# Four transformer blocks on eight cores: turned maxima through TensorE and ScalarE, freer PSUM banks, direct cross outputs

## The edit

- The ring of banks of every kind of product is widened: dense products may take any of the eight banks (before four or six), scores and transposed scores any of four pairs (before two and three), outputs of the cross-attentions any bank (before one per stream).
- `turn_max` starts with a product of the identity and the spread queries and accumulates the turned maxima onto it in PSUM; ScalarE copies the sum to the spread queries (`q_shifted`). The addition on VectorE (`q_max`) is gone.
- In `L0c`, `L1c` and `L2c` both outputs are scaled straight from PSUM by VectorE. Before, one of each two was first copied by ScalarE and scaled by GpSimd.
- The durations of the planner's model are revised, and `ORDER` is a new one for every kind of step.

```diff
-RINGS = {"dense": DENSE_BANKS, "first": DENSE_BANKS + SECOND_BANKS + PV_BANKS, "spread pairs": SPREAD_BANKS, "late": DENSE_BANKS + SECOND_BANKS,
-         "pairs": PAIR_BANKS, "any pairs": PAIR_BANKS + SECOND_BANKS[:1], "two pairs": SECOND_BANKS[:1] + PAIR_BANKS, "second": SECOND_BANKS, "last": LAST_BANKS, "pv0": PV_BANKS[:1], "pv1": PV_BANKS[1:]}
+RINGS = {"first": DENSE_BANKS + SECOND_BANKS + PV_BANKS, "late": SECOND_BANKS + DENSE_BANKS + PV_BANKS,
+         "pairs": PAIR_BANKS + SECOND_BANKS[:1] + PV_BANKS[1:], "last": LAST_BANKS + DENSE_BANKS + PV_BANKS[:1],
+         "pv": PV_BANKS + SECOND_BANKS + DENSE_BANKS, "pv0": PV_BANKS, "two pairs": PAIR_BANKS + SECOND_BANKS[:1] + PV_BANKS[1:]}
...
-    return "late" if name in LATE else "dense"
+    return "late"
...
+MAX_BY_SCALAR = {"L0s": (0, 1, 2, 3), "L1s": (0, 1, 2, 3)}
...
-def direct(g):
+DIRECT = ("L0c", "L1c", "L2c",)
+
+def direct(a, g):
 
-    return g == GROUPS // PAIR - 1
+    return a in DIRECT or g == GROUPS // PAIR - 1
...
 # TensorE, turn_max
+                        added = by_scalar(*args)
+                        if added:
+                            nc.tensor.matmul(bank((kind, args)), ident_bf[:, :], spread[a, "q"][:, g, :, S * s:S * s + S],
+                                             start=True, stop=False)
                         for b in range(PAIR):
                             for u in range(TILES):
                                 i = nc.tensor.matmul(bank((kind, args))[:, S * b + 128 * u:S * b + 128 * u + 128],
                                                      max_cols[:, turn_before(args)[0], u, b, :], ident_bf[:, :],
-                                                     start=True, stop=True)
+                                                     start=not added, stop=not added or (b, u) == (PAIR - 1, TILES - 1))
...
 # ScalarE
+                    elif kind == "q_shifted":
+                        a, s, g = args
+                        act.wait_ge(*at("max_turned", args))
+                        nc.scalar.activation(spread[a, "q"][:, g, :, S * s:S * s + S],
+                                             bank(("turn_max", args)).rearrange("p (b t) -> p b t", t=S),
+                                             ACT.Copy).then_inc(*mark("q_shifted", args))
```

More of the change, by code:

```diff
@@ L155, in cross_moved, with by_scalar, shift_kind @@
     return "cross_moved" if (u, n) in CROSS_MOVED else "turned_cross"
+def by_scalar(a, s, g):
+    return g in MAX_BY_SCALAR[a]
+def shift_kind(a, s, g):
+    return "q_shifted" if by_scalar(a, s, g) else "q_max"
+MAX_BY_SCALAR = {"L0s": (0, 1, 2, 3), "L1s": (0, 1, 2, 3)}
 def late(kind, name):
     return name in LATE or name == "L3s" and kind in ("project", "project_n", "x_add", "int_out", "pv_bank")
-def direct(g):
-    return g == GROUPS // PAIR - 1
+DIRECT = ("L0c", "L1c", "L2c",)
+def direct(a, g):
+    return a in DIRECT or g == GROUPS // PAIR - 1
 class Step:
@@ L179 @@
 TAKES = {
-    "tensor": {"to_v": 0.445, "down": 0.435, "project": 0.435, "project_n": 0.435, "center_vectors": 0.2, "turn_max": 0.23, "spread": 0.655, "score": 0.22, "score_t": 0.32,
-               "times_v": 0.47, "x_times_v": 0.47, "x_score": 0.6, "x_turn": 0.13, "x_score_t": 1.2, "context_k": 0.18, "context_v": 0.22, "fold_bias": 0.2,
-               "int_score": 0.25, "turn_probs": 0.45, "int_times_v": 0.42, "cross_score": 0.14,
+    "tensor": {"to_v": 0.445, "down": 0.435, "project": 0.435, "project_n": 0.435, "center_vectors": 0.2, "turn_max": 0.23, "spread": 0.655, "score": 0.22, "score_t": 0.225,
+               "times_v": 0.46, "x_times_v": 0.47, "x_score": 0.6, "x_turn": 0.13, "x_score_t": 1.2, "context_k": 0.22, "context_v": 0.22, "fold_bias": 0.2,
+               "int_score": 0.25, "turn_probs": 0.45, "int_times_v": 0.46, "cross_score": 0.14,
@@ L183 @@
                "turn_cross": 0.45, "cross_times_v": 0.14},
[L184 to L191, removed]
+    "vector": {"normalise": 0.85, "weight_mean": 0.39, "vectors_centred": 0.12, "row_max": 1.137, "mask_q": 0.196, "identity": 0.16, "out_sums": 0.336, "out_scale": 0.34, "max_hi": 0.09, "max_mid": 0.2, "q_max": 0.613, "centred_copy": 0.4, "fold_bias": 0.13, "x_q": 0.73, "x_max": 0.74, "x_hi": 0.2, "x_mid": 0.2, "x_rows": 0.36, "values": 0.53,
+               "context_v": 0.3, "integers": 1.05, "context_integers": 0.6, "int_max": 1.135, "int_moved": 0.61, "cross_moved": 0.6,
+               "int_bias": 0.13, "int_sum": 0.35, "cross_max": 0.65, "cross_sum": 0.1,
+               "cross_probs": 0.55, "x_moved": 0.607, "part_rest": 0.34, "part_lo": 0.333, "x_add": 0.395, "ff_add": 0.4, "gated": 0.4, "hidden": 0.4},
@@ new lines @@
+    "scalar": {"q_shifted": 0.49, "rstd": 0.83, "exp": 0.92, "out_reciprocals": 0.765, "x_exp": 0.92,
+               "int_exp": 0.76, "turned_probs": 0.57, "cross_exp": 1.58, "turned_cross": 0.9,
+               "context_k": 0.2, "spread_k": 0.58, "spread_q": 0.49, "part_hi": 0.28, "part_mid": 0.306, "square": 0.36, "out_copy": 0.3},
+    "gpsimd": {"clear_x_columns": 0.8, "weight_centred": 1.2, "fold_weight": 0.6, "clear_values": 2.4, "context_blocks": 1.2, "out_scale": 0.7, "mask_q": 0.4, "mask_k": 2.3, "int_bias": 0.2, "int_round": 0.67, "cross_round": 1.27},
@@ L197 @@
 ORDER = {
[L198 to L253, removed]
@@ L294 @@
-    "int_out": (1070, 1163, 1213, 1245),
-    "cross_score": (1152, 1167, 1134, 1141, 1183, 1188, 1190, 1208),
-    "cross_max": (1153, 1168, 1135, 1161, 1186, 1192, 1203, 1209),
-    "cross_exp": (1165, 1176, 1150, 1179, 1187, 1193, 1204, 1210),
-    "cross_sum": (1166, 1185, 1169, 1191, 1201, 1205, 1220, 1225),
-    "cross_round": (1178, 1189, 1170, 1195, 1202, 1206, 1229, 1236),
-    "cross_probs": (1184, 1194, 1196, 1199, 1219, 1221, 1235, 1237),
-    "turn_cross": (1197, 1200, 1222, 1238),
@@ L302 @@
-    "turned_cross": (1198, 1223),
-    "cross_times_v": (1211, 1212, 1243, 1244),
-    "cross_moved": (1207, 1239),
-    "store": (1268, 1288)}
+    "load": (75, 389, 114, 20, 375, 140, 209, 682, 578),
+    "identity": (33,),
+    "center_vectors": (27,),
+    "vectors_centred": (28,),
+    "weight_mean": (235, 401, 377, 322, 247, 155, 378, 640),
+    "weight_centred": (240, 559, 668, 535, 265, 361, 560, 800),
+    "fold_bias": (52, 53, 121, 122, 41, 45),
+    "fold_weight": (96, 554, 109),
+    "clear_x_columns": (228,),
@@ new lines @@
+    "center": (0, 1, 267, 359, 319, 387, 667, 768, 789, 887, 911, 744, 824, 844, 901, 919, 1078, 1205, 1156, 1238),
+    "square": (2, 3, 272, 368, 326, 417, 677, 776, 799, 895, 913, 747, 827, 852, 910, 924, 1082, 1216, 1164, 1245),
+    "variance": (4, 6, 277, 370, 330, 418, 691, 777, 803, 896, 916, 751, 828, 853, 912, 925, 1087, 1217, 1165, 1246),
+    "rstd": (5, 8, 279, 373, 331, 419, 692, 782, 805, 902, 917, 755, 829, 854, 914, 927, 1088, 1218, 1166, 1254),
+    "normalise": (7, 9, 388, 422, 748, 783, 858, 909, 918, 786, 837, 892, 915, 928, 1099, 1219, 1171, 1255),
@@ new lines @@
+    "to_q": (11, 17, 278, 334, 461, 467, 697, 807, 920, 753, 856, 1110, 1174),
+    "to_k": (10, 13, 439, 464, 929, 931),
+    "part_hi": (15, 12, 25, 18, 462, 449, 468, 465),
+    "part_rest": (16, 14, 26, 19, 463, 454, 471, 466),
+    "part_mid": (30, 21, 34, 29, 469, 457, 478, 472),
+    "part_lo": (36, 23, 35, 32, 481, 458, 487, 473),
+    "spread": (31, 59, 73, 101, 37, 40, 64, 68, 470, 482, 491, 512, 479, 498, 503, 510),
+    "spread_k": (42, 55, 76, 74, 44, 56, 67, 65, 476, 474, 496, 497, 480, 489, 504, 509),
@@ new lines @@
+    "spread_q": (60, 61, 104, 102, 49, 54, 81, 72, 484, 492, 518, 513, 500, 499, 522, 511),
+    "to_v": (24, 22, 477, 475, 935, 947),
+    "values": (38, 39, 485, 486, 948, 976),
+    "context_k": (112, 113, 105, 106, 87, 88, 459),
+    "context_v": (43, 47, 107, 108, 46, 48, 483, 488),
+    "context_integers": (460,),
+    "mask_k": (926,),
+    "context_blocks": (289, 166, 774),
+    "clear_values": (164,),
+    "score": (77, 80, 86, 91, 97, 103, 117, 124, 132, 133, 146, 150, 162, 170, 174, 185, 50, 57, 62, 66, 179, 193, 196, 202,
+        213, 220, 229, 239, 249, 256, 269, 276, 490, 493, 501, 505, 514, 516, 521, 525, 533, 540, 545, 550, 566, 571, 576, 582,
+        556, 591, 594, 599, 610, 616, 623, 628, 635, 645, 653, 660, 681, 688, 693, 702),
@@ new lines @@
+    "row_max": (84, 85, 92, 93, 100, 119, 120, 125, 142, 143, 151, 152, 169, 171, 175, 186, 51, 58, 63, 69, 180, 201, 203, 204,
+        214, 226, 230, 242, 257, 259, 270, 283, 494, 495, 502, 506, 515, 517, 526, 527, 534, 541, 549, 551, 570, 572, 580, 583,
+        557, 597, 598, 600, 611, 617, 629, 630, 636, 647, 654, 661, 689, 690, 694, 703),
+    "max_hi": (94, 126, 154, 188, 70, 205, 245, 285, 507, 528, 552, 584, 601, 631, 662, 704),
+    "max_mid": (95, 134, 168, 194, 71, 206, 246, 286, 508, 529, 553, 585, 602, 632, 663, 705),
@@ new lines @@
+    "turn_max": (110, 135, 172, 195, 78, 216, 252, 287, 519, 542, 565, 592, 614, 642, 672, 711),
```

(103 more changed lines are left out.)

41 lines of the change are left out of this document (removed).

## The program it belongs to

```python
def sdpa(q, k, v):                       # blocks L0, L1, L2: exact
    scores = jnp.einsum('bid,bjd->bij', q, k) * SCALE
    probs = jax.nn.softmax(scores, axis=2)
    return jnp.einsum('bij,bjd->bid', probs, v)

x = L0(x, ctx)      # self (512 keys), cross (77 keys), gated feed-forward
x = L1(ctx, x)      # self, cross, relu feed-forward; norm after each
x = L2(x, ctx)      # cross, norm after it
x = L3(x, ctx)      # self and cross on 8-bit integers, gated feed-forward
```

## Where the time went without the edit

| | |
|---|---|
| time, median of 3 runs | 320.33 us (320.09 to 320.89) |
| the profiled execution's own time | 319.96 us |
| its span on core 2, the slowest | 318.1 us (cores 314.9 to 318.1) |
| TensorE busy, of that line 1160 | 290.0 us, 55.4 us |
| VectorE, ScalarE, GpSimd busy | 232.8, 221.6, 69.3 us |
| chain that ended last, by engine | TensorE 54%, VectorE 31%, ScalarE 7%, issue 6% |
| granted clock | 0.989 on cores 1 to 3, 1.000 on the others |

### One profiled run, no edit

One profiled execution on the slowest core, in us unless ns is written; L12 is line 12 of the kernel. 1 busy time (PEld: TensorE's weight loads), 2 busy tenths in 40 slices (PEclk: granted clock), 3 DMA queues, 4 the chain that ended last, 5 costly groups with the idle time before them and its releaser, 6 DMA issues.

```text
span 318.1 us, 7792 instructions; the slowest of 8 cores (314.9 to 318.1 us)
## 1 busy us (share of the span) xinstructions
PE 290.0 (91%) x2862; PEld 184.6 (58%) x2862; DVE 232.8 (73%) x505; ACT 221.6 (70%) x414; POOL 69.3 (22%) x117
## 2 busy tenths in 40 slices
PE   8998999999899998899999999998999788989786
PEld 8765333436557665434334556565658666768675
DVE  3699999965538689889987463452537899997854
ACT  2758678868288676558686945645474399988795
POOL 8021001200036200000400000200000178673630
PEclk9999999999999999699999999999999999999999
DMA  6990000000000000000000000000000000000000
GB/s 116 248 302 20 2 1 2 2 0 2 2 2 2 3 0 2 0 2 2 0 3 2 2 0 2 3 0 0 2 2 1 2 0 0 5 0 2 3 0 20
DMA packets 3396, 6.04 MB, mean 19 GB/s; under 512 B 800, under 2 KB 2080, under 8 KB 3360
## 3 DMA queue, kind: packets, MB, share of 16 engines
q1 hardware_dynamic: 3360, 5.54, 6.4%
HBM read 5.41 MB, written 0.13 MB: 17 GB/s over the span
## 4 chain that ended last, share of the span: by engine, by line
PE 54%; DVE 31%; ACT 7%; issue 6%; POOL 0%; DVEq 0%; ACTq 0%; POOLq 0%
DVE neg_max L1837 10%; PE banks L1406 7%; PE banks L1160 6%; DVE neg_max L1929 4%; PE banks L1271 4%; PE banks L1329 4%; PE banks L1356 4%; PE banks L1288 4%; PE banks L1297 3%; PE banks L1192 3%; PE banks L1183 3%; PE banks L1393 3%; PE banks L1238 3%; DVE L0s_terms L1851 3%; PE banks L1202 2%
## 5 line engine op out<-in xcount | busy, mean ns | idle before, releaser
L1562 ACT ACTIVATE probs<-banks 128x1024 f32<-128x1024 f32 x64 | 63.7, 1023 | 24.9 <-PE banks L1393 24.5
L1837 DVE TENSOR_REDUCE neg_max<-banks 128x2 f32<-128x1024 f32 x64 | 76.0, 1219 | 4.0 <-PE banks L1356 3.2
L1160 PE MATMUL banks<-mean_weights 128*128 128x128 f32 x332 | 55.4, 299 | 1.7 <-POOL complement L1060 1.2
L1160 PEld LDWEIGHTS banks<-mean_weights 128*128 128x128 f32 x332 | 47.0, 203 | 10.9 <-issue 5.8
L1113 POOL TENSOR_TENSOR hidden<-hidden,out_sums 128x256 f32<-128x256 f32 x10 | 7.3, 730 | 157.8 <-ACT out_sums L1577 157.8
L1406 PE MATMUL banks<-probs,v_ones 128*32 128x256 f32 x512 | 38.9, 396 | 0.1
L1606 ACT ACTIVATE probs<-banks,neg_max_scaled,quant_scalars 128x512 f32<-128x512 f32 x32 | 24.8, 792 | 7.0 <-POOL neg_max_scaled L1128 6.9
L1553 ACT ACTIVATE probs<-banks 77x1024 f32<-77x1024 f32 x24 | 23.4, 1014 | 2.7 <-PE banks L1276 2.6
L1726 DVE TENSOR_REDUCE neg_max<-banks 128x8 f32<-128x616 f32 x24 | 18.1, 794 | 7.8 <-PE banks L1238 7.8
L1135 POOL TENSOR_SCALAR probs<-probs,prob_reciprocals 128x512 f32<-128x512 f32 x32 | 21.9, 693 | 4.2 <-DVE prob_reciprocals L1937 3.7
L1406 PEld LDWEIGHTS banks<-probs,v_ones 128*32 128x32 f32 x512 | 11.8, 110 | 13.9 <-issue 10.5
(11 more groups left out here) (179 smaller groups left out, 556.1 us busy)
## 6 DMA issues: line engine op xcount, KB each, us to landing
weights<-weights_in SPq DMA_DIRECT2D x3, 512.0 KB, 11.2
weights<-weights_in SPq DMA_DIRECT2D x3, 256.0 KB, 11.0
weights<-weights_in SPq DMA_DIRECT2D x1, 704.0 KB, 8.4
weights<-weights_in SPq DMA_DIRECT2D x1, 448.0 KB, 10.9
weights<-weights_in SPq DMA_DIRECT2D x2, 192.0 KB, 7.4
term_rows<-term_rows_in SPq DMA_DIRECT2D x4, 96.0 KB, 4.6
weights<-weights_in SPq DMA_DIRECT2D x1, 320.0 KB, 10.6
x<-x_t SPq DMA_DIRECT2D x2, 128.0 KB, 2.7
```

The source lines that it names most:

```text
L1160: nc.tensor.matmul(banks[:, place, 0:128], mean_w[:, :], mean_w[:, :], start=True, stop=True)
L1562: nc.scalar.activation(P[:, p.place["probs", args], :].rearrange("p (e q) -> p e q", e=PAIR), banks[:, place:place + PAIR, :], ACT.Exp, sc ...
L1837: nc.vector.tensor_reduce(nmax[:, ATTENTIONS.index(a), s, u, h:h + PAIR], banks[:, place:place + PAIR, :], AX.X, ALU.max, negate=True).the ...
```

## Forecast, written ahead of the run

VectorE was taken to set the pace in the two exact self-attentions, with ScalarE taking over in places after the change. The sum was 320.3 - 6 (additions moved) - 1.8 (direct outputs) = 312.5 us, range 306.5 to 318.0 us.

## Measured

The edit saved 4.9% of the run time.

The changed kernel takes 304.87 us (median of 4 runs, 304.24 to 305.42) against 320.4 us before: a ratio of 0.9513, with a 95% interval of 0.9486 to 0.954.

The account below looks back on a forecast made before the run.

Parts of the forecast that it names:

- banks and the new order are worth nothing certain: Whole kernel: more free banks and the new order add no certain gain, since queues there wait on data rather than banks.
- The additions, priced at 6 us: Two exact self-attentions: additions leave VectorE, 5.5 us each; 3 us counted per attention, as ScalarE becomes the limit in places.
- the pace of both self-attentions: Exact self-attentions: VectorE sets the pace, busy 34.25 of 36 us in the first and 38.28 of 44 us in the second.
- The warning that copies would queue behind exponentials: Self-attentions: products following a ScalarE copy also queue behind exponentials; one reason to count 3 us of 5.5 per attention.
- VectorE's idle time was taken as 1.75 us: Self-attentions: four bank pairs for both kinds of score recover only part of VectorE's 1.75 us idle, inside the 6 us.
- The direct outputs, priced at 1.8 us: Exact cross-attentions: 0.69 us per output, six outputs, 4.1 us; under half counted, as the other output ends later.
- The way to the slow side: Copies between exponentials lengthen ScalarE's queue, TensorE gaps lower its clock: 5 us lost, near 322 us; chance of slower 0.06.

## Review

### Why the prediction was right about the direction and wrong about the size

**What was predicted.** 312.5 us, from 320.3 - 6 - 1.8: 6 us for moving the additions of the turned maxima from VectorE to ScalarE, 1.8 us for scaling the first cross outputs straight from PSUM, and nothing for freer banks and the new order. The measured time is 304.87 us, so the direction was right and the gain was twice the one forecast, 15.5 us for 7.8.

**The step that failed.** It was the sentence that banks and the new order are worth nothing certain, since queues wait on data rather than banks. The part about banks held: more banks and bank pairs to choose from, in the old order and without the edits, took off 1.2 us (319.27 us). The part about the order did not. A queue that waits on data is just what another order changes: each engine runs its steps in a fixed sequence, and where the next one isn't ready, all behind it wait. With no edit of the work at all, a new order with the freer banks took the kernel to 312.32 us, 8.2 us below before; both edits on top, in the changed kernel's own order, are worth the other 7.4 us.

**The main cause** is therefore the new order, together with the freer banks, and it is shown from both sides: order and banks without either edit give 8.2 of the 15.5 us, and all edits in the old order give none of it but lose 8 us (328.38 us). The same edits, only placed otherwise, with slightly fewer banks to choose from and the planner's old durations, differ by 23.5 us. Order and banks were not parted in the new order: banks alone were worth 1.2 us in the old one, and the new order on the old banks was not run. The order in the run without edits is not the changed kernel's, but one that was fitted to the additions on VectorE; so 8.2 us is what one such order gives, and another may give more or less.

**Where the order works.** The table has the five stretches on a core whose granted clock stayed at 1.00, one core of each profiled execution, in us. "Outputs as before" is the changed kernel with the first cross outputs sent through ScalarE and GpSimd again (308.05 us).

| stretch | before | new order and banks, no edit | changed, outputs as before | changed |
|---|---|---|---|---|
| start and `L0s` | 73.7 | 72.6 | 70.9 | 72.6 |
| rest of block L0 | 40.5 | 40.5 | 37.4 | 35.7 |
| `L1s` | 61.5 | 60.8 | 59.1 | 58.2 |
| `L1c` to `L2c` | 70.6 | 64.9 | 67.4 | 65.9 |
| integer block | 70.1 | 69.1 | 69.7 | 69.7 |

The first row differs by up to 1.6 us between cores of one execution, so little can be read from it. What `L1c` to `L2c` gained, the new order without edits gains too, 5.7 us, and that is most of what this order gives. The rest of block L0 gained nothing from it. There the changed kernel's own order takes 37.4 us with the outputs as before and 35.7 us with direct ones, and it keeps 35.6 us even with the additions back on VectorE; all edits in the old order leave 40.2 us. So in this stretch too the order counts, and about 1.7 us are the direct outputs. Which single exchanges of steps do it was not taken apart.

**The additions, priced at 6 us.** VectorE was rightly seen as the pace of both self-attentions: with a new order and the additions still on it, it waited only 0.7 us ahead of its row maxima. The copy on ScalarE took 0.60 us as the row for a copy of that shape said. What the move is worth can't be read from its own duration, though: in the old order the edits cost time, and taken back in the new order it costs 20.3 us (325.21 us) for 10.9 us of additions, as TensorE then waits for them with all products behind and its clock falls to 0.953 to 0.968. As an estimate, the move is worth 4.2 us: both edits are worth 7.4 us with each version in an order of its own, less the 3.2 us of the direct outputs, which were undone in place and may be priced too high. That is below the 6 us forecast. What ScalarE's idle time ahead of the exponentials shows is the move and the order together: 24.9 us before, 23.0 us with a new order alone, 18.2 us with all edits in the old order, 8.9 us with both. The warning that copies would queue behind exponentials is not borne out as it was told: in the old order VectorE's wait ahead of its row maxima did rise from 4.0 to 18.6 us, but products waited for the copies themselves for only 2.0 us.

One reading was short, too. VectorE's idle time was taken as 1.75 us, which is that of the first window; in the second it was 44.00 - 38.28 = 5.72 us, and no term of the sum stood for it.

**The direct outputs, priced at 1.8 us.** Put back, they cost 3.2 us (308.05 us), out of the 4.1 us that copy and slower multiplication add up to. The term was mis-sized: the first output was taken to be mostly hidden behind the second. That more of it lies on the path in the denser order is argued and not shown; the two stretches with cross-attentions grew by 1.7 and 1.5 us. That both edits together measured 7.4 us where 7.8 us had been forecast is partly luck: one term was too large and the other too small.

**The way to the slow side** was told as copies between exponentials and a falling clock. The clock of the changed kernel fell hardly further than that of before (0.983 to 1.000 over all its runs, against 0.989 to 1.000). The prediction did not weigh a way to the fast side as carefully, and its range ended at 306.5 us.
